# Attention's division and output projection moved from the last stage into the first two chunks of the local layers

## The edit

In chunks 0 and 1 of the local layers, once for each of the 8 windows from W = 1 on (and once more at the end of W = 7), one 512-token chunk of attention's output is divided and projected. The sums of all 64 units are inverted once, go to DRAM and come back broadcast over partitions, in place of the matmuls with 0/1 weights. ScalarE copies the projected chunk to SBUF and it is stored to DRAM (`s_dram`). The wait for `o_dram` stands no longer at the end of global attention but in the layers' DMA queue. After the last projection of the layers, six of the eight chunks are loaded into the place of the projection's weights. `combine` then loads the other two chunks and all of `x` at once, and keeps silu, product (one half on VectorE, one on GpSimd), transposes, sum and store; its loop over batches becomes straight code for 8 chunks.

```diff
--- before.py
+++ after.py
@@ global_attention @@
-                for c in range(2):
-                    sp.wait_ge(o_stored[c], UNITS // 2 * 16)
@@ Weights @@
+    def early_s(self, c):
+
+        return self.wqkv[c // 3][:, :, c % 3 * CH:(c % 3 + 1) * CH].bitcast(F32)
+
+    def load_s(self, sp, s_dram, s_in):
+        for c in range(EARLY):
+            sp.dma_start(self.early_s(c), s_dram[c]).then_inc(s_in, 16)
@@ local_layers @@
+        o_raw, o_inv, o_n, w_out, s_sb = hidden[:, 0:KD, :], hidden[:, KD:2 * KD, :], mid[:, :, 1:], dev, gate
+        sums, inv_sums = hidden[:, 0, :], hidden[:, 2 * KD, :]
@@ TensorE @@
+                def project_o(c):
+                    if c == 0:
+                        pe.wait_ge(w_out_in, 16)
+                    pe.wait_ge(divided, c + 1)
+                    for m in range(KD):
+                        if c:
+                            pe.wait_ge(s_copied, KD * (c - 1) + m + 1)
+                        for f in range(KD):
+                            mm = nc.tensor.matmul(ffn[m][:, :], w_out[:, f * D + m * P:f * D + (m + 1) * P], o_n[:, f, :], start=(f == 0), stop=(f == KD - 1))
+                        mm.then_inc(s_ready, 1)
...
+                        if forward and w == 0 and isinstance(g, int) and g == 2:
+                            pe.wait_ge(s_copied, KD * CHUNKS)
...
                             tails(g, lf)
                         if mid_:
                             scores(W, w, 0)
+                        if not forward and W:
+                            project_o(W - 1)
...
                             down(g, lf, 0)
                         if mid_:
                             scores(W, w, 1)
+                        if not forward and W == CHUNKS - 1:
+                            project_o(W)
@@ SyncE @@
+                def store_s(sp, c):
+                    sp.wait_ge(s_copied, KD * (c + 1))
+                    sp.dma_start(s_dram[c], s_sb[:, :, :]).then_inc(s_stored, 16)
...
+                sp.dma_start(w_out[:, :].rearrange("p (k n) -> p k n", k=KD), w_out_t.rearrange("(k p) n -> p k n", p=P)).then_inc(w_out_in, 16)
+                for c in range(2):
+                    sp.wait_ge(o_stored[c], UNITS // 2 * 16)
+                sp.dma_start(sums, o_dram.rearrange("u (s r) n -> (u s) r n", r=2 * G_DIM)[:, 0, :]).then_inc(sums_in, 16)
+                sp.wait_ge(inverted, 1)
+                sp.dma_start(inv_dram.rearrange("u s n -> (u s) n"), inv_sums).then_inc(inv_stored, 16)
+                sp.wait_ge(inv_stored, 16)
+                for c in range(CHUNKS):
+                    if c:
+                        sp.wait_ge(divided, c)
+                    for f in range(KD):
+
+                        src = o_dram.rearrange("(i u) (j h r) n -> i h (u j) r n", u=4, j=2, h=2)[2 * (c // 2) + f, c % 2]
+                        sp.dma_start(o_raw[:, f, :], src[:, 1:1 + G_DIM, :]).then_inc(o_in, 16)
+                        src = inv_dram.rearrange("(i u) (j h) n -> i h (u j) n", u=4, j=2)[2 * (c // 2) + f, c % 2]
+                        sp.dma_start(o_inv[:, f, :], src.unsqueeze(1).broadcast_to([8, G_DIM, CH])).then_inc(o_in, 16)
+                    if c:
+                        store_s(sp, c - 1)
+                store_s(sp, CHUNKS - 1)
...
+                sp.wait_ge(s_stored, 16 * CHUNKS)
+                sp.wait_ge(v_mm, WPC * LAST)
+                wt.load_s(sp, s_dram, s_stored)
@@ ScalarE @@
+                def take_s(c):
+                    if c:
+                        act.wait_ge(s_stored, 16 * c)
+                    for m in range(KD):
+                        act.wait_ge(s_ready, KD * c + m + 1)
+                        nc.scalar.copy(s_sb[:, m, :], ffn[m][:, :]).then_inc(s_copied, 1)
...
+                        if not forward and W:
+                            take_s(W - 1)
                         if mid_:
                             exponentials(W)
+                        if not forward and W == CHUNKS - 1:
+                            take_s(W)
@@ VectorE @@
+                def divide(c):
+                    dve.wait_ge(o_in, 16 * 2 * KD * (c + 1))
+                    if c:
+                        dve.wait_ge(s_ready, KD * c)
+                    nc.vector.tensor_tensor(o_n, o_raw, o_inv, ALU.mult).then_inc(divided, 1)
+
+                def invert():
+                    dve.wait_ge(sums_in, 16)
+                    nc.vector.reciprocal(inv_sums, sums).then_inc(inverted, 1)
...
+                        if not forward and W == 0:
+                            invert()
+                        if not forward and W:
+                            divide(W - 1)
...
                             normalise(W, 1)
+                        if not forward and W == CHUNKS - 1:
+                            divide(W)
@@ combine @@
+        s_late = sb("s_late", [P, CHUNKS - EARLY, KD, CH])
+        x_in = sb("c_x_in", [P, CHUNKS, 4, D])
...
+        attention = lambda n, k: wt.early_s(n)[:, k, :] if n < EARLY else s_late[:, n - EARLY, k, :]
...
+                for n in range(CHUNKS):
+                    if n == 3:
+                        for c in range(EARLY, CHUNKS):
+                            sp.dma_start(s_late[:, c - EARLY, :, :], s_dram[c]).then_inc(s_late_in, 16)
+                    load_x(n)
+                for n in range(CHUNKS):
+                    sp.wait_ge(summed, 2 * n + 2)
+                    dst = out[n // 2, n % 2 * CH:(n % 2 + 1) * CH, :].rearrange("(t p) n -> p t n", p=P)
+                    sp.dma_start(dst, result[:, n % 2, :, :]).then_inc(out_stored[n % 2], 16)
                 for c in range(2):
+                    sp.wait_ge(out_stored[c], 16 * CHUNKS // 2)
             @block.scalar
             def _(act):
+                for n in range(CHUNKS):
+                    for k in range(KD):
+                        if n >= 2:
+                            act.wait_ge(gated_done[k], n - 1)
+                        nc.scalar.activation(silu[:, n % 2, k, :], xnt[:, k, n, 1:], ACT.Silu).then_inc(silu_done[k], 1)
+            @block.gpsimd
+            def _(pool):
+                for n in range(CHUNKS):
+                    arrived(pool, n)
+                    pool.wait_ge(silu_done[1], n + 1)
+                    if n >= 2:
+                        pool.wait_ge(turned_back, 2 * n - 2)
+                    nc.gpsimd.tensor_tensor(gated[:, n % 2, 1, :], attention(n, 1), silu[:, n % 2, 1, :], ALU.mult).then_inc(gated_done[1], 1)
             @block.vector
             def _(dve):
+                def gate(n):
+                    arrived(dve, n)
+                    dve.wait_ge(silu_done[0], n + 1)
+                    if n >= 2:
+                        dve.wait_ge(turned_back, 2 * n - 2)
+                    nc.vector.tensor_tensor(gated[:, n % 2, 0, :], attention(n, 0), silu[:, n % 2, 0, :], ALU.mult).then_inc(gated_done[0], 1)
+                def add(n):
+                    dve.wait_ge(x_arrived[n], 16)
+                    if n >= 2:
+                        dve.wait_ge(out_stored[n % 2], 16 * (n // 2))
                     for m in range(2):
+                        dve.wait_ge(turned_back, 2 * n + m + 1)
+                        nc.vector.tensor_tensor(result[:, n % 2, 2 * m:2 * m + 2, :].rearrange("p t n -> p (t n)"), ps_t[n % 2][m][:, :],
+                                                x_in[:, n, 2 * m:2 * m + 2, :].rearrange("p t n -> p (t n)"), ALU.add).then_inc(summed, 1)
+                gate(0)
+                for n in range(CHUNKS):
+                    if n + 1 < CHUNKS:
+                        gate(n + 1)
+                    add(n)
             @block.tensor
             def _(pe):
+                for n in range(CHUNKS):
+                    for k in range(KD):
+                        pe.wait_ge(gated_done[k], n + 1)
+                    if n >= 2:
+                        pe.wait_ge(summed, 2 * n - 2)
                     for m in range(2):
                         for t in range(2):
                             for k in range(KD):
+                                q = slice((2 * m + t) * P, (2 * m + t + 1) * P)
+                                mm = nc.tensor.transpose(ps_t[n % 2][m][:, t * D + k * P:t * D + (k + 1) * P], gated[:, n % 2, k, q], wt.ident[:, :])
                         mm.then_inc(turned_back, 1)
```

More of the change, by code:

```diff
@@ L330, in _, with global_attention @@
                 body(B - 1, False, True)
-def global_attention(nc, wt, ident_in, qs_dram, ks_dram, v_dram, stored, o_dram):
+def global_attention(nc, wt, ident_in, qs_dram, ks_dram, v_dram, stored, o_dram, o_stored):
     with ExitStack() as ctx:
@@ L380, in global_attention @@
         o_copied = sem("o_copied")
-        o_stored = [sem(f"o_stored{c}") for c in range(2)]
         HALF = 2 * TILES
@@ L751 @@
 LAST = DEPTH * CHUNKS
+EARLY = 6
 QK_SCALE = 8.0
@@ L848, in load_small, with local_layers @@
                 get(self.lnp[l][:, 1, :], ln_b[l].rearrange("(k p) -> p k", p=P))
-def local_layers(nc, wt, xpos, q_scale, k_scale, xnt):
```

(117 more changed lines are left out.)

## What the kernel has to compute

```python
x = L0_attn_x                                  # (4, 1024, 256)
xn = _layernorm(x, axis=-1)
s = _L0_attn_ref(xn, L0_attn_w_qkv, L0_attn_w_out)      # global attention, 16 heads of 16
g = _silu(_L0_ffn_ref(xn, ...))                         # two local layers: windows of 128, 8 heads of 64, gated FFN
x = x + s * g

# the end of _L0_attn_ref
attn = jax.nn.softmax(scores, axis=-1)
out = jnp.einsum('bhlm,bmhd->blhd', attn, v).reshape(B, L, D)
return jnp.einsum('bld,ed->ble', out, w_out)
```

## Baseline

| what | before |
|---|---|
| median of 3 runs (lowest to highest) | 2440.17 us (2438.77 to 2447.61) |
| the profiled execution's own time | 2444.06 us |
| its span in the trace | 2442.3 us |
| PE, DVE, ACT, POOL busy, share of the span | 93%, 66%, 56%, 24% |
| start of `combine`, us from the span's start | 2369.85 |

### Its profile

The page is one execution under the profiler, slowest core; times in us unless marked ns, Lnnn a source line. Parts: engine busy times, 40 slices in busy tenths (PEclk is TensorE's granted clock), DMA queues, the critical chain, the costliest instruction groups (busy, mean ns, idle before and its releaser), DMA issues. The chain is left out here.

```text
span 2442.3 us, 40512 instructions
## 1 busy us (share of the span) xinstructions
PE 2274.1 (93%) x12576; PEld 1315.1 (54%) x12576; DVE 1623.6 (66%) x3777; ACT 1371.3 (56%) x2570; POOL 597.0 (24%) x482
## 2 busy tenths in 40 slices
PE   7969999999999978999999999899999999999868
PEld 4533333333333336666666667567567666666534
DVE  5678999999999926565665556556556556556326
ACT  2216777777777756565555456456456546556321
POOL 4411200000000025333233333233233233323000
PEclk9968999999999989999999999999999999999989
DMA  4584212211112010000000000000100000000016
GB/s 144 182 249 132 57 43 60 61 52 55 50 52 61 27 46 1 1 1 1 0 0 0 0 0 26 1 1 9 35 1 1 0 0 0 0 0 0 1 35 186
DMA packets 71891, 95.83 MB, mean 39 GB/s; under 512 B 13884, under 2 KB 49168, under 8 KB 71696
## 3 DMA queue, kind: packets, MB, share of 16 engines
q1 hardware_dynamic: 71808, 94.78, 12.9%
HBM read 60.67 MB, written 39.49 MB: 41 GB/s over the span
## 5 line engine op out<-in xcount | busy, mean ns | idle before, releaser
L655 DVE TENSOR_REDUCE maxima<-ps_m 128x1 f32<-128x512 f32 x1024 | 635.2, 684 | 63.5 <-PE ps_m L546 59.5
L718 ACT ACTIVATE probs<-ps_st 128x1024 f32<-128x1024 f32 x512 | 496.1, 1021 | 173.1 <-PE ps_st L578 171.5
L546 PE MATMUL ps_m<-k_st,q_st 48*128 48x512 f32 x1024 | 390.7, 468 | 31.8 <-DVE k_st L682 16.2
L1246 ACT ACTIVATE l_probs<-l_probs,l_neg_max 128x256 f32<-128x256 f32 x512 | 254.1, 497 | 222.4 <-DVE l_neg_max L1375 222.4
L578 PE MATMUL ps_st<-q_st,k_st 50*128 50x512 f32 x1024 | 306.5, 426 | 2.7 <-DMA q_st<-max_rows 1.6
L1375 DVE CUSTOM_DVE_ANT_1 l_probs<-ring,l_mask 128x256 f32<-128x256 f32 x384 | 140.1, 421 | 226.9 <-PE ring L1072 226.4
L578 PEld LDWEIGHTS ps_st<-q_st,k_st 50*128 50x128 f32 x1024 | 160.6, 186 | 223.5 <-ACT probs L718 190.3
L1225 ACT COPY p_turned<-ring 128x512 f32<-128x512 f32 x256 | 145.2, 600 | 235.3 <-PE ring L1032 235.3
L591 PE MATMUL ps_o<-probs,v_st 128*32 128x512 f32 x2048 | 274.3, 608 | 0.6 <-ACT probs L718 0.6
L546 PEld LDWEIGHTS ps_m<-k_st,q_st 48*128 48x128 f32 x1024 | 172.0, 190 | 148.2 <-DVE maxima L655 125.4
L992 POOL TENSOR_SCALAR clipped<-sumsq 128x16 f32<-128x16 f32 x64 | 16.1, 252 | 769.3 <-DVE sumsq L1352 769.3
(11 more groups left out here) (150 smaller groups left out, 3808.5 us busy)
## 6 DMA issues: line engine op xcount, KB each, us to landing
qs<-split SPq DMA_DIRECT2D x16, 512.0 KB, 3.5
ks<-split SPq DMA_DIRECT2D x16, 512.0 KB, 5.1
q_st<-qs SPq DMA_DIRECT2D x64, 128.0 KB, 2.6
k_st<-ks SPq DMA_DIRECT2D x64, 128.0 KB, 3.2
o<-o_sb SPq DMA_DIRECT2D x32, 256.0 KB, 2.4
x_in<-in_L_attn_x_dram SPq DMA_DIRECT2D x8, 512.0 KB, 5.9
v<-v_sb SPq DMA_DIRECT2D x16, 256.0 KB, 4.7
q_st<-qs SPq DMA_DIRECT2D x64, 64.0 KB, 2.9
```

The source lines that it names most:

```text
L546: nc.tensor.matmul(bank(base, use)[:, :], q_st[u][r, qt * P:(qt + 1) * P], k_st[u][r, h * CH:(h + 1) * CH], start=True, stop=True).then_in ...
L655: nc.vector.tensor_reduce(maxima[:, par, side(e), tile + e // 4, e % 2:e % 2 + 1], bank(base, k + e)[:, :], AX_X, ALU.max).then_inc(m_used, 1)
L718: nc.scalar.activation(probs[:, kt % 4, j, :], ps_st[j][:, :], ACT.Exp, scale=float(G_DIM) ** -0.5).then_inc(exp_done, 1)
L1246: nc.scalar.activation(probs[:, head, :], probs[:, head, :], ACT.Exp, bias=neg_max[:, head:head + 1], scale=-1.0, accum_out=total[:, head: ...
```

## Timing with the edit

The edit hardly moved the run time (-0.45%).

| what | before | after |
|---|---|---|
| median of 13 runs each | 2440.17 us | 2428.77 us |
| ratio of after to before, 95% interval | | 0.9955 (0.9947 to 0.9963) |
| the profiled execution's own time | 2444.06 us | 2428.44 us |
| span in the trace | 2442.3 us | 2426.3 us |
| start of `combine` | 2369.85 | 2392.37 |

The kernel got 11.4 us faster. One run of it took 4110.28 us, and one of the last experiment 4117.45 us; these two are left out of the ratios and hardly move the medians. The page of after: span, busy TensorE, and by line the chain that ended last.

A forecast was written before the change was run, and what follows sets the result against it. The prediction took transfers to bound the last stage and TensorE's added projections to lengthen the layers: 26 us gained there, 2 from a wait, 20 lost, so 8 us gained and 2432 us, 8 times in 10 between 2418 and 2447.

The forecast's parts named there:

- the range: Whole kernel: between 2418 and 2447 us, 8 times in 10, around a forecast of 2432 us.
- The last stage: `combine`: left bound by transfers once reciprocal, spreading and projection leave its chain; 46 us in all, a gain of 26 us.
- the 180 to 310 GB/s of the stage before: Last stage: DMA rates mostly in this range, so 9.4 MB alone need 30 to 52 us.
- the stores stand behind the loads: Last stage: all loads, about 22 us, are queued ahead of the stores, which have only two result buffers.
- its 9.4 MB: Last stage: bytes left to move, eight 512 KB loads of x, eight 512 KB stores, two late chunks of s.
- The windows in between: Local layers: projection fills TensorE's 1.76 us idle between the halves of the scores; seven windows get 1.85 us longer.
- The eighth chunk: Local layers, chunks 0 and 1: the eighth projection adds its whole 3.6 us.
- The first chunk: Local layers: the first division hangs on a chain of four transfers and the reciprocal; 3 us added.
- The start of the layers: Wait for attention's stores no longer holds up the layers: 2 us gained.
- 26 + 2 - 20 = 8: Whole kernel: 26 us from the last stage, 2 from the wait, less 20 lost in the layers; 8 us gained.
- the two transfer terms: Last stage: about 22 us for all loads, then the stores, each landing in some 3 to 5 us; 46 us together.

The follow-up runs named there:

- the last experiment: The kernel after, with none of the eight chunks of s loaded under the layers, all loaded in the last stage: 2436.58 us, ratio 0.9982 to before.

## Afterwards

### Why the prediction was right in its time and wrong in its terms

**The outcome and its main cause.** The kernel got 11.4 us faster (2440.17 to 2428.77 us; 8 us were forecast, inside the range). The cause is a trade. The last stage, `combine`, fell from 72.5 to 33.9 us, 38.5 us gained, and attention's division and projection, put into the first two chunks of the local layers, cost about 28 us there. With that work alone taken out of the layers the kernel took 2400.88 us, so that work costs 27.9 us, and the rest of the change gains 39.8 us against the 2440.68 us that the kernel before took beside it.

**The last stage: right in mechanism, mis-sized by 12.5 us.** The prediction gave it 46 us, a gain of 26: 22 us for ten loads of 512 KB, then 24 us for eight stores of 512 KB. It took 33.9. Both terms were about 6 us too large.

The step that failed in the first is the reading of the DMA rate. The prediction took the 180 to 310 GB/s of the stage before as what the transfers can do. But in the middle of that stage TensorE was busy for 25.90 of 28 us and VectorE for 22.75, at 229 GB/s, and behind its first 9 us the chain that ended last held no transfer at all: matmuls, reciprocals and the steps between them set the pace, and the loads followed it. Once the transfers lay queued they ran at 362 GB/s over 13 us. By the bytes moved, the ten loads (5.24 MB) were done some 16 us into the stage. The rate fell at about 2411.5 us, when the first two stores were done as well.

The eight stores needed the other 17.5 us, 2.2 us a store and not 3, since two are in flight at a time and a store took 3.0 us to land, against 4.9 before. That the stores stand behind the loads was right: the first took 9.0 us, the second 8.70, later ones in the chain 2.5. "DMA: Bandwidth & Descriptors" in the Trainium skill, section "Queues, rings and completion order", states that each DMA engine consumes the descriptors of a ring in ring order, and the trace agrees.

**What the 38.5 us are made of.** The kernel before, with nothing but reciprocal, spreading, division and projection taken from its last stage, has a stage of 53.3 us: 19.2 us are the removed computation with its operands. The kernel after, with all of s loaded in the last stage, moves as many bytes and has a stage of 42.8 us: 10.5 us come from the rebuilding (operands issued in order and ahead, straight code, GpSimd's half of the product), which the runs don't separate further. Loading six chunks of s under the layers gives the last 8.8 us, down to 33.9. These shares hold for this order of the three steps. All of x ahead is not needed for that: with two buffers for x the kernel after took 2429.78 us, 1 us more. The prediction named the removed computation as what leaves the chain, and counted the early chunks only through its 9.4 MB.

**The windows in between: 1.85 us each were forecast, 1.13 came.** A window is 128 tokens of the local layers. Where the projection stands between the two halves of the scores it fills an idle gap of 1.76 us, as forecast. In the five windows in which nothing else happens, a window grew from 15.16 to 16.29 us. The difference from the forecast comes from TensorE's clock (rows of the stretch from 930 to 1012 us, first before, then after; the third and second columns from the end are the granted clock and the DMA share):

```profile
930.00:1012.00 82.00, 68.76 (x486) 51.76 (x483) 52.48 (x181) 50.70 (x141) 40.31 (x22) 0.94 0.00 1
```

```profile
930.00:1012.00 82.00, 79.49 (x515) 53.62 (x515) 55.86 (x167) 52.78 (x142) 37.41 (x20) 1.00 0.27 97
```

Before, TensorE was busy for 68.76 of 82 us and the granted clock was 0.94 on average, so it spent part of the time at 1.2 GHz; with the projections it was busy for 79.49 us and stayed at 1.00, which is 2.4 GHz. The stretches between the starts of the scores of two neighbouring windows show what it is worth: one of the kernel before at the full clock, one of it with a part at the lower clock, and one of after.

```profile
945.55:959.94 14.39, 12.16 (x91) 9.13 (x91) 9.23 (x32) 9.51 (x27) 6.05 (x5) 1.00 0.00 1
990.35:1006.29 15.94, 13.70 (x90) 10.29 (x91) 11.06 (x35) 9.63 (x27) 7.68 (x5) 0.89 0.00 1
```

```profile
999.99:1016.17 16.18, 15.71 (x98) 10.48 (x99) 10.91 (x35) 10.43 (x29) 7.27 (x5) 1.00 0.27 98
```

At the full clock the window grew from 14.39 to 16.18 us, by 1.8 us, which is the forecast. The window before that ran in part at the lower clock was 1.6 us longer, and after has none of that kind. It is not the place of the window that makes it: the window that took 14.39 us above took 15.92 us, at a granted clock of 0.89, in the kernel before with the computation taken out of its last stage, whose layers are the same. With the gap filled the clock stayed up, which the forecast had left out, and that gave back 0.7 us a window on average. No run changes the clock alone.

**The eighth chunk: 3.6 us were forecast, 11 to 13 us measured.** The prediction counted its matmuls alone. With its division, projection and copy left out the kernel took 2415.98 us, 12.8 us less, in runs that spread over 7 us; by the traces, the windows around it got 11.4 us shorter. The division stands in VectorE's program behind the normalisation of window 7, and the projection in TensorE's ahead of the next chunk's: TensorE idles 5.90 us, comes back at the lower clock (0.50 granted from 1028.0 to 1030.5 us) and needs 5.17 us where the seventh chunk needed 3.71.

**The first chunk: 3 us were forecast, 10.8 us measured** (with the 1.85 us of every window, 4.85 were forecast). The operands of the first division come by a chain, one link after another: a reciprocal of 3.34 us from 899.39 on, its store, after which the next loads are issued at 905.01, and these loads, done only at 914.41. The loads of attention's raw outputs, which don't need the reciprocal, stand behind it in the queue too. VectorE waits for it 4.64 us, and since the division stands ahead of the masks of the same window, the whole window waits. TensorE was idle for 8.14 us and then ran the projection in 5.84 us, at a granted clock of 0.50 at first. Without the inversion and its round trip the kernel took 2421.61 us, 7.2 us less, with an idle time of 1.70 us and a projection of 3.68 us, and the window took 14.55 us in place of 23.15. The 10.8 us are those of one trace: other kernels with the same code there had windows 8.3 to 11.6 us longer than before.

**The start of the layers: 2 us were forecast, 1.8 us came.** TensorE's idle time ahead of the layers' first projection fell from 6.12 to 4.36 us. Kernels with and without the change there show the same two values. The first row is from the kernel before with the computation taken out of its last stage, the second from the kernel after without attention's work in the layers:

```profile
889.17 0.77 PE L1019 MATMUL ps_q<-wqkv_high,h_high 128*128 128x512 f32 x1 [6.12 <-DVE h_low L1338]
```

```profile
888.43 0.77 PE L1037 MATMUL ps_q<-wqkv_high,h_high 128*128 128x512 f32 x1 [4.35 <-DVE h_low L1382]
```

The layers of the profiled execution before started 4.8 us later than those of after (901.77 and 896.95 for the first sum of squares). Only 1.8 us of that belong to the change: a kernel with the attention stage of before had its first sum of squares at 897.47. The other 3 us are put down to variation between executions ahead of the changed code; the execution profiled before was itself 3.9 us slower than the median of its kernel. That is most of why the traces lie 16.0 us apart and the medians 11.4.

**The sum.** By the trace: 38.5 + 1.8 - 28.5 + 1.2 (the rest of the layers, no more than variation) = 13.0 us gained; the interval of the ratio is 9 to 13 us. By the prediction: 26 + 2 - 20 = 8. The gain was taken 12.5 us too small and the price 8.5 us too small, and the two errors cancelled for the most part. So the forecast time was right in part by luck. The places of the gain and of the price were right, and so was the price of a middle window at the full clock; the two transfer terms and the first and the last chunk were mis-sized.

### What to carry to other kernels

A DMA rate read in a stretch where the queue waits for a compute engine is no limit of the DMA; look at which engine is full there, and size the transfers by a stretch in which they lie queued. Work that is moved into another stage's gaps is nearly free only in the steady part (here 1.1 us a window for 3.7 us of matmuls, with 0.7 us given back by the clock): price the first piece by the chain that feeds it and the last by what still runs beside it, since here these two cost more than 20 of the 28 us. When a gain and a price are both taken too small, the errors cancel in the total; a right total says little then, so check each term in the trace.

### What the runs showed of the hardware

VectorE's product of two SBUF operands (128x1024) took 1.22 us in window 7, and 2.92 us in window 1, where GpSimd ran its own product of 128x1024 from 914.36 to 916.26 us in the same time. Two subtractions of 128x512 that read two SBUF tiles took 3.44 us at 1016.08 with GpSimd's addition of 128x1024 from 1016.47 to 1018.97 beside them, and 1.29 us at 942.63 in the kernel before, ahead of GpSimd's addition at 944.15. "SBUF — State Buffer" in the Trainium skill, section "SBUF: two separate sides", states that VectorE and GpSimd share a pair of ports that one of them holds for a whole instruction, an operation of VectorE with two SBUF inputs among the cases. These durations agree. Two others don't: both of the fast ones, 1.22 us at 1014.28 and 1.29 us at 942.63, ran while GpSimd was in an operation of only 128x16, its power of 2.93 us (from 1013.57, and from 941.25 in the kernel before). There the measurement decides: this small operation did not hold VectorE up.

```profile
1013.57 2.93 POOL L1012 TENSOR_TENSOR inv_norm<-clipped,halves 128x16 f32<-128x16 f32 x1
...
1014.28 1.22 DVE L1439 TENSOR_TENSOR mid<-hidden 128x1024 f32<-128x1024 f32 x1
```

The transfers did not show such a thing: from window 2 to 7 the DMA moved 97 GB/s under the layers, and every window kept to 16.2 to 16.3 us, which is the full-clock window before (14.39 us) and the forecast 1.85 us.
